# A graph network's third layer: batch norm, residual and layer norm of graphs 1 to 7 moved into the last layer, products read back on GpSimd's queue

## The chip, the cores and the metric

The kernel runs on one core of a Trainium2 chip. The metric is the device time of one execution in microseconds (us), the median of several runs. The profile is of one further execution.

The core's engines: TensorE multiplies matrices (PE in the profile; PEld is its weight load), VectorE (DVE) and ScalarE (ACT) do elementwise work, GpSimd (POOL) too, more slowly, and SyncE (SP) issues transfers. Each runs its own list of instructions in order; semaphores order them against each other. SBUF is the memory on the core, PSUM the buffer that TensorE writes.

## The reference

Eight graphs of 1024 nodes with 128 features, one adjacency matrix. Four layers, each followed by a residual and a layer norm over the features:

```python
x = _layernorm(x + _L0_gnn_ref(x, adj, ...))   # graph attention
x = _layernorm(x + _L1_gnn_ref(x, adj, ...))   # three propagation steps
x = _layernorm(x + _L2_gnn_ref(x, adj, ...))   # propagation, linear, batch norm, relu, linear, batch norm
x = _layernorm(x + _L3_gnn_ref(x, W, adj))     # attention with 4 heads of 32, masked by adj
```

The part of the third layer that matters here:

```python
h = jax.nn.relu(_batchnorm(x @ W1.T + b1, g1, be1))
out = h @ W2.T + b2
out = _batchnorm(out, g2, be2)     # mean and variance over all rows of all 8 graphs
```

The last batch norm needs the products of all graphs before it can be applied to any: per feature it is a scale and a shift. Applying it, the residual and the layer norm are then separate for each graph. All data is float32.

## The kernel before

x lies in SBUF for all graphs (keep.x_all, 128 rows by 8 tiles of 128 features a graph). The layers run one after another, each a block of its own at whose end all engines meet.

**The third layer's output stage** (`layer2_output`) has two halves. In the first, for each graph, ScalarE applies the first batch norm and relu (L1174), TensorE multiplies (L1153), VectorE adds the bias into oT (L1207) and takes statistics. Then the terms of the second batch norm are made. In the second half, for each graph: ScalarE applies them to the product, features by nodes (L1186); TensorE turns it in eight transposes (L1161); VectorE adds x (L1217) and takes statistics of eight tiles (L123, L127); GpSimd makes the reciprocal deviations (L174 to L179, a power among them); ScalarE writes the normalised x, eight tiles (L186). Two buffers for each kind let two graphs overlap.

**The last layer** (`layer3`) is attention. A graph has 32 steps, one for each head and tile of rows, 8 steps for a pair of row tiles. The order of all engines is written out by hand in `walk`, which calls each engine's `step(at, st)`; at(k) is the graph to which step k belongs, and st + STEPS means the next graph. In a step, TensorE turns the exponentials of step st (L1442, eight transposes), does a preparation group for the next graph if the table PREP has one, multiplies the scores of step st + 3 (L1459, into one of two buffers pS) and, in even steps, sums values for the pair before (L1473). VectorE first does the row minima of step st + 2 (L1583), then copies half of the turned exponentials (L1592, in three steps of four), then in a pair's turn `finish` and `statistics` of the output; ScalarE does exponentials (L1531) and copies (L1539). The scores of step st + 3 wait for the minimum of step st + 1, and the transposes of step st for the exponential of st, thus for the minimum of st.

The preparation of the next graph: GpSimd copies x into v_n (`take_x`, L1399, step 8); TensorE turns it in two groups (X, steps 10 and 11, L1427), multiplies K (12, 13) and later Q and V. K and Q are split in a high and a low part, hi_s and lo_s. SyncE stores the parts to DRAM and loads them back, stacked four times (`stack_k` in step 14, `stage_q` and `stack_q` later). All groups use one PSUM buffer, p_prep; the semaphore x_left counts when it is free again. For graph 0 there is no step before it: the groups run ahead of the steps, and its loads come straight out of hi_s and lo_s (`load_first`, then 16 loads for the second half of q, semaphore q_in1).

## Time and profile before

| | us |
|---|---|
| median of 3 runs | 1537.22 (1536.77 to 1538.16) |
| the profiled execution | 1536.33 |
| its span in the profile | 1534.5 |
| TensorE busy in the span | 1415.8 |
| VectorE / ScalarE / GpSimd busy | 1035.2 / 911.9 / 267.9 |

The third layer's output stage ends at 944.0 us of the span; the rest, to the end, is the last layer. Times of the profile are counted from the span's start. A row of the timeline is one instruction or several alike: start, length, engine, line, operation, tile written <- tile read, and in brackets how long the engine stood idle before it and what ended that. "us to landing" of a transfer is counted from its issue.

### The profile page before, as it was taken

The page shows a single profiled execution, that of the slowest core. Times are in us where ns is not written, and L with a number is a line of the kernel's source. Part 1 is how long each engine was busy: PE and PEld are TensorE (multiplying, and loading weights), DVE is VectorE, ACT ScalarE, POOL GpSimd, SP SyncE. Part 2 cuts the span into 40 slices and gives each one's busy share as a digit, 9 for nine tenths or more (in the row PEclk, how much of TensorE's full clock was granted, in tenths as well). Part 3 has the DMA queues.
Part 4 walks back from the last instruction along what each step waited for, and adds up shares of the span by engine and source line. Part 5 has one row for each costly group of instructions (what it writes and reads, how often), then busy time and mean ns, then how long its engine had stood idle before and what let it go on. Part 6 is the DMA issues. An engine that isn't in the chain of part 4 may idle for free. (4 is left out here: it accounts for less than half of the span.)

```text
span 1534.5 us, 27803 instructions
## 1 busy us (share of the span) xinstructions
PE 1415.8 (92%) x9364; PEld 1100.4 (72%) x9364; DVE 1035.2 (67%) x2095; ACT 911.9 (59%) x1667; POOL 267.9 (17%) x406
## 2 busy tenths in 40 slices
PE   6999999979999999999589853899999999999997
PEld 4788888858888888888478432666666666666665
DVE  5988888943342242332378564789888898889897
ACT  3666666652141141232423556899998898889896
POOL 1244433310010010100180022011111111111112
PEclk9999999989999999999889975899999999999999
DMA  7000000000000000000000001352533334251510
GB/s 223 1 1 1 0 0 0 0 25 1 1 0 0 0 0 0 0 0 0 13 1 1 0 0 30 101 136 70 126 90 92 90 94 126 56 144 36 145 39 15
DMA packets 39939, 63.64 MB, mean 41 GB/s; under 512 B 4896, under 2 KB 22688, under 8 KB 39840
## 3 DMA queue, kind: packets, MB, share of 16 engines
q1 hardware_dynamic: 39456, 61.56, 15.4%
q8 instruction: 59, 0.97, 0.3%
q10 hardware_dynamic: 384, 0.79, 0.2%
q14 instruction: 40, 0.33, 0.1%
HBM read 39.26 MB, written 18.87 MB: 38 GB/s over the span
## 5 line engine op out<-in xcount | busy, mean ns | idle before, releaser
L1583 DVE CUSTOM_DVE_ANT_0 l_e_s<-l_pS,keep_neg_a 128x1024 f32<-128x1024 f32 x256 | 311.9, 1219 | 32.3 <-PE l_pS L1459 24.7
L1531 ACT ACTIVATE l_e_s<-l_e_s,l_rmin 128x1024 f32<-128x1024 f32 x256 | 296.3, 1157 | 15.0 <-DVE l_rmin L1583 14.5
L1442 PEld LDWEIGHTS l_pE<-keep_ident,l_e_s 128*128 128x128 f32 x2048 | 222.0, 141 | 97.3 <-issue 86.1
L1442 PE MATMUL l_pE<-keep_ident,l_e_s 128*128 128x128 f32 x2048 | 279.7, 280 | 8.5 <-issue 5.6
L679 PE MATMUL l_ps<-graph_a2t,l_n_hi 128*128 128x512 f32 x512 | 200.9, 392 | 4.4 <-DVE l_n_lo L802 4.4
L679 PE MATMUL l_ps<-graph_a2t,l_n_lo 128*128 128x512 f32 x512 | 200.3, 391 | 0.0
L1459 PE MATMUL l_pS<-l_k,l_q 128*128 128x512 f32 x512 | 192.7, 458 | 8.2 <-DMA l_q<-l_lo_s 8.2
L1539 ACT COPY l_et<-l_pE 128x512 f32<-128x512 f32 x256 | 148.9, 582 | 36.8 <-PE l_pE L1442 34.7
L1592 DVE COPY l_et<-l_pE 128x512 f32<-128x512 f32 x192 | 132.1, 688 | 16.7 <-PE l_pE L1442 15.7
L1473 PE MATMUL l_pV<-l_et,l_v_n 128*32 128x256 f32 x2048 | 136.4, 385 | 0.0
L140 POOL TENSOR_TENSOR l_ln_ve<-l_ln_mv,l_ln_consts 128x2 f32<-128x2 f32 x64 | 12.8, 200 | 673.4 <-DVE l_ln_mv L127 673.4
L423 ACT ACTIVATE l_e_s<-l_e_s,l_rmin 128x1024 f32<-128x1024 f32 x64 | 73.7, 1152 | 86.9 <-DVE l_rmin L523 86.7
L372 PE MATMUL l_pV<-l_et,l_h_n 128*128 128x256 f32 x512 | 120.9, 379 | 1.7 <-DVE l_y L537 1.7
L679 PEld LDWEIGHTS l_ps<-graph_a2t,l_n_hi 128*128 128x128 f32 x512 | 96.7, 189 | 24.4 <-issue 4.6
L809 DVE TENSOR_TENSOR l_f_lo<-l_ps,l_f_hi 128x512 fp32r<-128x512 f32 x48 | 32.6, 691 | 116.6 <-ACT l_f_hi L761 116.6
L679 PEld LDWEIGHTS l_ps<-graph_a2t,l_n_lo 128*128 128x128 f32 x512 | 96.7, 189 | 19.8
L372 PEld LDWEIGHTS l_pV<-l_et,l_h_n 128*128 128x128 f32 x512 | 96.7, 189 | 17.1 <-issue 2.1
L1473 PEld LDWEIGHTS l_pV<-l_et,l_v_n 128*32 128x32 f32 x2048 | 53.7, 109 | 61.7 <-issue 37.7
L1459 PEld LDWEIGHTS l_pS<-l_k,l_q 128*128 128x128 f32 x512 | 80.7, 194 | 22.6 <-issue 17.5
L761 ACT ACTIVATE l_f_hi<-l_ps 128x512 fp32r<-128x512 f32 x48 | 28.0, 595 | 107.1 <-PE l_ps L679 106.9
L511 DVE TENSOR_TENSOR l_t_s<-l_pS,keep_neg_a 128x1024 f32<-128x1024 f32 x64 | 78.0, 1219 | 18.7 <-PE l_pS L359 18.4
L523 DVE CUSTOM_DVE_ANT_0 l_e_s<-l_e_s,l_t_s 128x1024 f32<-128x1024 f32 x64 | 78.4, 1225 | 0.2 <-DVE l_e_s L518 0.2
(219 smaller groups left out, 2524.9 us busy)
## 6 DMA issues: line engine op xcount, KB each, us to landing
l_k<-k_stage SPq DMA_DIRECT2D x28, 512.0 KB, 8.1
l_q<-q_stage SPq DMA_DIRECT2D x56, 256.0 KB, 5.0
keep_x_all<-in_x SPq DMA_DIRECT2D x8, 512.0 KB, 7.1
l_a_f<-in_adj SPq DMA_DIRECT2D x8, 512.0 KB, 9.4
out_x<-l_y SPq DMA_DIRECT2D x32, 128.0 KB, 1.8
k_stage<-l_hi_s SPq DMA_DIRECT2D x7, 512.0 KB, 2.6
k_stage<-l_lo_s SPq DMA_DIRECT2D x7, 512.0 KB, 3.6
q_stage<-l_hi_s SPq DMA_DIRECT2D x7, 512.0 KB, 2.6
```

The lines of the kernel that those rows point to most:

```text
L372: last = nc.tensor.matmul(pV[:, 0, :], h_n[par][:, j, :], et[ib % 2][:, j, :], start=j == 0, stop=j == NT - 1)
L423: nc.scalar.activation(e_s[:, st % 4, :], e_s[:, st % 4, :], ACT.Exp, bias=rmin[:, st:st + 1], scale=-1.0, accum_out=rsum[:, st:st + 1]).t ...
L511: nc.vector.tensor_tensor(t_s[:, st % 4, :], pS[st % 2][:].rearrange("p a b -> p (a b)"), keep.neg_a[:, st, :], ALU.mult).then_inc(s["t_do ...
L523: nc.vector.tensor_tensor_reduce(out=e_s[:, st % 4, :], in0=e_s[:, st % 4, :], in1=t_s[:, st % 4, :], scale=1.0, scalar=3e38, op0=ALU.add, ...
L679: last = nc.tensor.matmul(bank(job)[:], v[:, at:at + P], keep.a2t[:, t, n * BANK:(n + 1) * BANK], start=t == 0 and k == 0, stop=t == NT - ...
L1442: last = nc.tensor.transpose(pE[k][:, j * P:(j + 1) * P], e_s[:, st % 4, (4 * k + j) * P:(4 * k + j + 1) * P], keep.ident[:])
L1459: last = nc.tensor.matmul(pS[st % 2][:, k, :], q4[:, h, at:at + P], k4[par][:, h, k * BANK:(k + 1) * BANK], start=True, stop=True)
L1473: last = nc.tensor.matmul(pV[h * HD:(h + 1) * HD, :], v_n[par][:, j, h * HD:(h + 1) * HD], et[ib % 2][:, h, j, :], start=j == 0, stop=j == ...
L1531: nc.scalar.activation(e_s[:, st % 4, :], e_s[:, st % 4, :], ACT.Exp, bias=rmin[:, st:st + 1], scale=-1.0, accum_out=rsum[:, st // 8, st % ...
L1539: nc.scalar.copy(et[ib % 2][:, h, 0:4, i2 * P:(i2 + 1) * P], pE[0][:].rearrange("p (j i) -> p j i", i=P))\
L1583: nc.vector.tensor_tensor_reduce(out=e_s[:, st % 4, :], in0=pS[st % 2][:].rearrange("p a b -> p (a b)"), in1=keep.neg_a[:, 2 * ib + i2, :] ...
L1592: nc.vector.tensor_copy(et[ib % 2][:, h, 4:8, i2 * P:(i2 + 1) * P], pE[1][:].rearrange("p (j i) -> p j i", i=P))\
```

## The change

In the output stage only graph 0 goes through the second half, with all statistics by a new class, `GraphNorm`: VectorE takes bn_stats of eight tiles, GpSimd combines them in nine small operations, and the normalising, in place in x_all, is split (three tiles on ScalarE, five on VectorE). SyncE stores the products of graphs 1 to 7 to DRAM (o_spill) as they are made.

In the last layer, during the steps of the graph before: GpSimd issues the load of the product, 512 KB, into lo_s in step 0 (`load_z`; for graph 1 it waits until all of graph 0's loads have landed, else until Q's store has); VectorE applies the batch norm in step 3 (`affine`); TensorE turns in two groups in steps 4 and 5 (Z); VectorE adds x (`add_z`) in these and takes the statistics in step 6; GpSimd combines them after its step 6; VectorE normalises four tiles each in steps 9 and 10. `take_x` moves from step 8 to 10 and waits for the normalising, X and K move by two steps, `stack_k` from 14 to 16.

```diff
--- before.py
+++ after.py
...
+class GraphNorm:
...
+    def __init__(self, m):
+        self.stats = m.sb("gn_stats", [P, NT, 6])
...
+    def statistics(self, nc, y):
+        for t in range(NT):
+            nc.vector.bn_stats(self.stats[:, t, :], y[:, t * C:(t + 1) * C]).then_inc(self.stats_done, 1)
...
+    def pool_init(self, nc, pool):
+        for k, value in enumerate((-0.5, 1.0 / C, 0.25, EPS, -0.5)):
+            nc.gpsimd.memset(self.consts[:, k, :], value).then_inc(self.own, 1)
+        pool.wait_ge(self.own, 5)
...
+    def pool(self, nc, pool, n):
...
+        own = 5 + 8 * n
+        neg_mean, var = self.mv[:, :, 0], self.mv[:, :, 1]
...
+        def after(sem, value):
+            pool.wait_ge(sem, value)
+            pool.sem_inc(self.passed, 1)
...
+        after(self.stats_done, (n + 1) * NT)
+        nc.gpsimd.tensor_tensor(self.sums[:], self.stats[:, :, 1:3], self.stats[:, :, 4:6], ALU.add).then_inc(self.own, 1)
+        nc.gpsimd.tensor_tensor(self.diff[:], self.stats[:, :, 1], self.stats[:, :, 4], ALU.subtract).then_inc(self.own, 1)
+        after(self.own, own + 1)
+        nc.gpsimd.tensor_tensor(self.mv[:], self.sums[:], self.consts[:, 0:2, :].rearrange("p k w -> p w k"), ALU.mult).then_inc(self.own, 1)
+        after(self.own, own + 2)
+        nc.gpsimd.tensor_tensor(self.diff[:], self.diff[:], self.diff[:], ALU.mult).then_inc(self.own, 1)
+        after(self.own, own + 4)
+        nc.gpsimd.tensor_tensor(self.diff[:], self.diff[:], self.consts[:, 2, :], ALU.mult).then_inc(self.own, 1)
+        nc.gpsimd.tensor_tensor(self.rstd[:], var, self.consts[:, 3, :], ALU.add).then_inc(self.own, 1)
+        after(self.own, own + 6)
+        nc.gpsimd.tensor_tensor(self.diff[:], self.diff[:], self.rstd[:], ALU.add).then_inc(self.own, 1)
+        after(self.own, own + 7)
+        nc.gpsimd.tensor_tensor(self.rstd[:], self.diff[:], self.consts[:, 4, :], ALU.pow).then_inc(self.own, 1)
+        after(self.own, own + 8)
+        nc.gpsimd.tensor_tensor(self.shift[:], neg_mean, self.rstd[:], ALU.mult).then_inc(self.terms, 1)
...
+    def vector(self, nc, dve, y, tiles):
+        for t in tiles:
+            nc.vector.tensor_scalar(y[:, t * C:(t + 1) * C], y[:, t * C:(t + 1) * C], self.rstd[:, t:t + 1], self.shift[:, t:t + 1],
+                                    ALU.mult, ALU.add).then_inc(self.normed, 1)
...
+    def scalar(self, nc, act, y, tiles):
+        for t in tiles:
+            nc.scalar.activation(y[:, t * C:(t + 1) * C], y[:, t * C:(t + 1) * C], ACT.Identity, bias=self.shift[:, t:t + 1],
+                                 scale=self.rstd[:, t:t + 1]).then_inc(self.normed, 1)
...
+        t2["scale"], t2["shift"] = keep.o_scale, keep.o_shift
...
+        norm = GraphNorm(m)
...
+        x_0 = keep.x_all[:, 0:BC]
...
+        @block.sync
+        def _(sp):
+            for b in range(1, NB):
+                sp.wait_ge(s["o_done"], b + 1)
+                sp.dma_start(keep.o_spill[b], oT[:, b * N:(b + 1) * N]).then_inc(s["spilled"], 16)
+            sp.wait_ge(s["spilled"], 16 * (NB - 1))
...
-            over_graphs(pool, 0, 0, normalise)
+            norm.pool(nc, pool, 0)
...
             over_graphs(pe, 0, 0, product)
-            over_graphs(pe, 0, 0, turn)
+            pe.wait_ge(s["z_done"], 1)
+            for t in range(NT):
+                last = nc.tensor.transpose(pz[:, t // 4, (t % 4) * P:(t % 4 + 1) * P], z[:, t * P:(t + 1) * P], keep.ident[:])
+            last.then_inc(s["z_ps"], 1)
...
-                if behind := at(-2):
-                    b, par = behind
-                    norm.scalar(nc, act, y[:, par], keep.x_all[:, bass.ds(b * BC, BC)].rearrange("p (t c) -> p t c", c=C), b, par)
...
+            over_graphs(act, 0, 0, rectify)
             act.wait_ge(s["bn2"], 1)
-            over_graphs(act, 0, 2, second)
+            nc.scalar.activation(z[:], oT[:, 0:N], ACT.Identity, bias=keep.o_shift[:], scale=keep.o_scale[:]).then_inc(s["z_done"], 1)
+            act.wait_ge(norm.terms, 1)
+            norm.scalar(nc, act, x_0, range(0, 3))
...
-            def second(at):
-                b, par = at(0)
-                dve.wait_ge(s["z_ps"], b + 1)
-                norm.wait_slot(dve, b)
-                nc.vector.tensor_tensor(y[:, par].rearrange("p t c -> p (t c)"), flat(pz[par]), keep.x_all[:, bass.ds(b * BC, BC)], ALU.add)\
-                    .then_inc(s["y_done"], 1)
-                dve.wait_ge(s["y_done"], b + 1)
-                norm.vector(nc, dve, y[:, par], b, par)
...
+            over_graphs(dve, 0, 0, evacuate)
             dve.wait_ge(s["stats"], NB * HALVES)
             batch_norm_terms(nc, dve, stats2[:], l2.p2[:, 1:2], l2.p2[:, 2:3], t2, (s["own2"], s["var2"], s["rstd2"]), 0, s["bn2"])
-            over_graphs(dve, 0, 0, second)
+            dve.wait_ge(s["z_ps"], 1)
+            nc.vector.tensor_tensor(x_0, flat(pz), x_0, ALU.add).then_inc(s["y_done"], 1)
+            dve.wait_ge(s["y_done"], 1)
+            norm.statistics(nc, x_0)
+            dve.wait_ge(norm.terms, 1)
+            norm.vector(nc, dve, x_0, range(3, NT))
...
-    X, K, V, Q = range(4)
-    PREP = {10: (X, 0), 11: (X, 1), 12: (K, 0), 13: (K, 1), 20: (Q, 0), 21: (Q, 1), 22: (V, 0), 23: (V, 1)}
+    X, K, V, Q, Z = range(5)
+    PREP = {4: (Z, 0), 5: (Z, 1), 12: (X, 0), 13: (X, 1), 14: (K, 0), 15: (K, 1), 20: (Q, 0), 21: (Q, 1), 22: (V, 0), 23: (V, 1)}
...
+    BEFORE = sum(kind == Z for kind, _ in ORDER)
...
+        z = as_f32(lo_s[:])
...
-                if st == 14 and (later := at(st + STEPS)):
+                if st == 16 and (later := at(st + STEPS)):
                     stack_k(later[0], later[1])
...
+            for name in ("x_ps", "x_left"):
+                pool.sem_inc(s[name], BEFORE)
             norm.pool_init(nc, pool)
+            graph_norm.pool_init(nc, pool)
...
             def take_x(b, par):
 
                 if not isinstance(b, int) or b > 1:
                     pool.wait_ge(s["v_ps"], (b - 1) * PAIRS + CREDIT["v_ps"])
+                    pool.sem_inc(s["passed"], 1)
+                if not isinstance(b, int) or b > 0:
+                    pool.wait_ge(graph_norm.normed, b * NT)
+                    pool.sem_inc(s["passed"], 1)
                 nc.gpsimd.tensor_copy(v_n[par][:].rearrange("p t c -> p (t c)"), keep.x_all[:, bass.ds(b * BC, BC)]).then_inc(s["x_cur"], 1)
 
+            def load_z(b, par):
+                if isinstance(b, int) and b == 1:
+                    pool.wait_ge(s["q_in1"], FIRST_LOADS)
+                    for h in range(NH):
+                        pool.wait_ge(s[f"first{h}"], 16 * 2 * 4)
+                else:
+                    pool.wait_ge(s["q_out"], 32 * (b - 1))
+                    pool.sem_inc(s["passed"], 1)
+                pool.dma_start(z, keep.o_spill[bass.ds(b, 1)].rearrange("o p n -> p (o n)")).then_inc(s["z_in"], 16)
             def step(at, st):
-                if st == 8 and (later := at(STEPS)):
+                if st == 0 and (later := at(st + STEPS)):
+                    load_z(later[0], later[1])
+                if st == 10 and (later := at(st + STEPS)):
                     take_x(later[0], later[1])
                 if (behind := at(st - 14)) and behind[2] % 8 == 7:
                     n, v = behind[0] * PAIRS + behind[2] // 8, behind[2] // 8
                     norm.pool(nc, pool, y[:, v % 2], y[:, v % 2], n, v % 2)
+                if st == 6 and (later := at(st + STEPS)):
+                    graph_norm.pool(nc, pool, later[0] - 1)
...
+                if kind == Z and n == 0:
+                    pe.wait_ge(s["z_done"], b)
...
-                    if j == 0:
+                    if (kind, n) == (X, 0):
                         pe.wait_ge(s["x_cur"], b + 1)
                     free(pe, "x_left", b * NP + j)
...
-                if kind == X:
+                if kind == Z:
+                    for t in range(4):
+                        at = (4 * n + t) * P
+                        last = nc.tensor.transpose(pX[:, t * P:(t + 1) * P], z[:, at:at + P], keep.ident[:])
+                elif kind == X:
                     for t in range(4):
...
-                if st in PREP and (later := at(st + STEPS)):
+                if st in PREP and PREP[st][0] != Z and (later := at(st + STEPS)):
                     prepare(later[0], later[1], *PREP[st])
...
+            def affine(b, par):
+                dve.wait_ge(s["z_in"], 16 * b)
+                dve.sem_inc(s["passed"], 1)
+                nc.vector.tensor_scalar(z[:], z[:], keep.o_scale[:], keep.o_shift[:], ALU.mult, ALU.add).then_inc(s["z_done"], 1)
+            def add_z(b, par, n):
+                dve.wait_ge(s["x_ps"], b * NP + ORDER.index((Z, n)) + 1)
+                dve.sem_inc(s["passed"], 1)
+                x_half = keep.x_all[:, bass.ds(b * BC + n * BANK, BANK)]
+                nc.vector.tensor_tensor(x_half, p_prep[:], x_half, ALU.add).then_inc(s["x_left"], 1)
...
-                if st in PREP and (later := at(st + STEPS)):
-                    prepare(later[0], later[1], *PREP[st])
-
-            for kind, n in ORDER:
+                if later := at(st + STEPS):
+                    x_g = keep.x_all[:, bass.ds(later[0] * BC, BC)]
+                    if st == 3:
+                        affine(later[0], later[1])
+                    elif st in PREP and PREP[st][0] == Z:
+                        add_z(later[0], later[1], PREP[st][1])
+                    elif st == 6:
+                        done(dve, "x_left", later[0] * NP + BEFORE)
+                        dve.sem_inc(s["passed"], 1)
+                        graph_norm.statistics(nc, x_g)
+                    elif st in (9, 10):
+                        dve.wait_ge(graph_norm.terms, later[0])
+                        dve.sem_inc(s["passed"], 1)
+                        graph_norm.vector(nc, dve, x_g, range(4 * (st - 9), 4 * (st - 8)))
+                    elif st in PREP:
+                        prepare(later[0], later[1], *PREP[st])
...
+        keep.o_scale, keep.o_shift = m.sb("o_scale", [P, 1]), m.sb("o_shift", [P, 1])
+        keep.o_spill = nc.dram_tensor("o_spill", (NB, P, N), F32, kind="Internal").ap()
```

## Rows read from the trace of the kernel before

**Rows 1.** Stretches: length; PE, PEld, DVE, ACT, POOL busy (instructions); PE clock; DMA; GB/s

```profile
899.00:944.90 45.90, 15.48 (x64) 12.69 (x64) 27.22 (x137) 34.42 (x72) 17.61 (x32) 0.50 0.00 0
944.90:949.70 4.80, 4.74 (x12) 2.96 (x13) 0.22 (x1) 1.77 (x3) 1.17 (x3) 0.50 0.00 0
1030.00:1100.00 70.00, 69.83 (x620) 48.34 (x618) 62.49 (x125) 63.48 (x117) 9.43 (x18) 1.00 0.39 99
```

**Rows 2.** Timeline, output stage's second half: start, length, engine, line, operation, count

```profile
899.09 2.37 ACT L1186 ACTIVATE l2o_r_f<-l_hT,l2p_bn_shift,l2p_bn_scale 128x1024 f32<-128x1024 f32 x2 [9.38 <-DVE l2p_bn_shift L1095]
...
903.65 1.64 DVE L123 BATCH_NORM_STATS2 l2o_ln_stats<-l2o_r_f 128x6 f32<-128x128 f32 x8
...
905.91 0.20 POOL L174 TENSOR_TENSOR l2o_ln_ve<-l2o_ln_mv,l2o_ln_consts 128x8 f32<-128x8 f32 x1 [7.43 <-DVE l2o_ln_mv L127]
...
906.36 1.65 POOL L177 TENSOR_TENSOR l2o_ln_rstd<-l2o_ln_ve,l2o_ln_consts 128x8 f32<-128x8 f32 x1
...
940.86 3.18 ACT L186 ACTIVATE keep_x_all<-l2o_r_f,l2o_ln_shift,l2o_ln_rstd 128x128 f32<-128x128 f32 x8 [1.01 <-POOL l2o_ln_shift L179]
```

**Rows 3.** DMA issues of the whole span: tiles, queue, count, KB each, us to landing

```profile
l_k<-k_stage SPq DMA_DIRECT2D x28, 512.0 KB, 8.1
...
k_stage<-l_hi_s SPq DMA_DIRECT2D x7, 512.0 KB, 2.6
...
l_q<-l_lo_s SPq DMA_DIRECT2D x12, 64.0 KB, 2.0
l_w_f<-in_L_gnn_W SPq DMA_DIRECT2D x1, 512.0 KB, 4.0
```

**Rows 4.** Timeline, graph 0 of the last layer, VectorE and SyncE's queue

```profile
971.92 0.69 DVE L1592 COPY l_et<-l_pE 128x512 f32<-128x512 f32 x1
...
974.24 5.02 SPq L1312 DMA_DIRECT2D l_q<-l_lo_s  x8
```

**Rows 5.** Timeline, graph 1 of the last layer, VectorE and TensorE

```profile
1039.68 1.22 DVE L1583 CUSTOM_DVE_ANT_0 l_e_s<-l_pS,keep_neg_a 128x1024 f32<-128x1024 f32 x1
...
1041.42 1.23 DVE L1583 CUSTOM_DVE_ANT_0 l_e_s<-l_pS,keep_neg_a 128x1024 f32<-128x1024 f32 x1
...
1041.97 0.71 PE L1459 MATMUL l_pS<-l_k,l_q 128*128 128x512 f32 x2
...
1045.39 1.23 DVE L1583 CUSTOM_DVE_ANT_0 l_e_s<-l_pS,keep_neg_a 128x1024 f32<-128x1024 f32 x1 [0.27 <-PE l_pS L1459]
...
1053.97 0.60 PE L1427 MATMUL l_p_prep<-keep_ident,l_v_n 128*128 128x128 f32 x4
...
1054.32 0.71 PE L1459 MATMUL l_pS<-l_k,l_q 128*128 128x512 f32 x2
...
1054.96 1.07 PE L1473 MATMUL l_pV<-l_et,l_v_n 128*32 128x256 f32 x16
...
1055.51 1.22 DVE L1583 CUSTOM_DVE_ANT_0 l_e_s<-l_pS,keep_neg_a 128x1024 f32<-128x1024 f32 x1
...
1058.67 1.02 PE L1434 MATMUL l_p_prep<-l_xT,keep_w_qkv 128*128 128x512 f32 x2
...
1060.09 1.07 PE L1473 MATMUL l_pV<-l_et,l_v_n 128*32 128x256 f32 x16
...
1061.09 1.09 PE L1442 MATMUL l_pE<-keep_ident,l_e_s 128*128 128x128 f32 x8
```

**Rows 6.** Lines L518 and L1053: min/median/max in ns, first and last start

```profile
L518 DVE TENSOR_SCALAR l_e_s<-l_t_s x64: 684/692/2856, 21.1 to 305.2; 128x1024 f32<-128x1024 f32 x64
...
L1053 DVE TENSOR_SCALAR l2h_spread<-keep_ident,l_dinv x8: 272/274/1130, 771.8 to 774.6; 128x128 f32<-128x128 f32 x8
```

**Rows 7.** Timeline of GpSimd in graph 1 of the last layer

```profile
1031.08 0.61 POOL L146 TENSOR_TENSOR l_y<-l_y,l_ln_rstd 128x256 f32<-128x256 f32 x1 [0.18 <-POOL l_ln_rstd L143]
...
1047.79 1.04 POOL L1399 COPY l_v_n<-keep_x_all 128x1024 f32 x1 [0.26 <-PE l_pV L1473]
```

**Rows 8.** Line L1342, the 28 loads of k

```profile
DMA to landing us min/median/max: 4.8/8.1/11.6
```

More of the change, by code:

```diff
@@ L187, in scalar @@
                                  scale=self.rstd[:, slot, t:t + 1]).then_inc(self.normed, 1)
+class GraphNorm:
+    def __init__(self, m):
+        self.stats = m.sb("gn_stats", [P, NT, 6])
+        self.sums, self.mv, self.consts = m.sb("gn_sums", [P, NT, 2]), m.sb("gn_mv", [P, NT, 2]), m.sb("gn_consts", [P, 5, NT])
+        self.diff, self.rstd, self.shift = (m.sb(f"gn_{n}", [P, NT]) for n in ("diff", "rstd", "shift"))
+        self.stats_done, self.own, self.terms = m.sem("gn_stats_done"), m.sem("gn_own"), m.sem("gn_terms")
+        self.normed, self.passed = m.sem("gn_normed"), m.sem("gn_passed")
+    def statistics(self, nc, y):
[35 more added lines that the diff above has]
+                                 scale=self.rstd[:, t:t + 1]).then_inc(self.normed, 1)
@@ L1155, in product, with rectify @@
                 last.then_inc(s["o_ps"], 1)
-            def turn(at):
-                b, par = at(0)
-                pe.wait_ge(s["z_done"], b + 1)
-                for t in range(NT):
-                    last = nc.tensor.transpose(pz[par][:, t // 4, (t % 4) * P:(t % 4 + 1) * P], z[:, par, t * P:(t + 1) * P], keep.ident[:])
-                last.then_inc(s["z_ps"], 1)
             over_graphs(pe, 0, 0, product)
-            over_graphs(pe, 0, 0, turn)
+            pe.wait_ge(s["z_done"], 1)
+            for t in range(NT):
+                last = nc.tensor.transpose(pz[:, t // 4, (t % 4) * P:(t % 4 + 1) * P], z[:, t * P:(t + 1) * P], keep.ident[:])
+            last.then_inc(s["z_ps"], 1)
         @block.scalar
         def _(act):
-            def rectify(b, par):
+            def rectify(at):
+                b, par = at(0)
                 if not isinstance(b, int) or b >= 2:
@@ L1201, in _, with evacuate @@
                                  (s["own1"], s["var1"], s["rstd1"]), k, s["bn1"])
-            def first(at):
+            def evacuate(at):
                 b, par = at(0)
@@ L1481, in turn_out @@
                     pe.wait_ge(s["turned_left"], b * PAIRS + ib)
-                last_graph = isinstance(b, int) and b == NB - 1
-                done(pe, "x_left", (b + 1) * NP + (0 if last_graph else sum(st < 8 * ib + 16 for st in PREP)))
+                left = NB - 1 - b if isinstance(b, int) else NB
+                later = range(0, min(left, 2) * STEPS, STEPS)
+                done(pe, "x_left", (b + 1) * NP + sum(first + st < 8 * ib + 16 for first in later for st in PREP))
                 for i2 in range(2):
@@ L1498, in step @@
                     attend(behind[0], behind[1], behind[2] // 8, ATTEND[behind[2] % 8])
-            done(pe, "x_left", 0)
-            for kind, n in ORDER:
+            done(pe, "x_left", BEFORE)
+            for kind, n in ORDER[BEFORE:]:
                 prepare(0, 0, kind, n)
```

35 lines of the change are left out of this document (10 added, 25 removed).

## The prediction

> **What bounds the kernel now.** I read the busy time by stage first, then the timelines around the two places that the diff touches. The page's shares are averages over stages with different limits, so the reader should go by stage [rows 1]: from 899.0 to 944.9, the second half of the third layer's output stage, TensorE is busy 15.5 of 45.9 us, VectorE 27.2 and ScalarE 34.4. None is full: a ring through all four engines sets the time. From 1030 to 1100, the last layer, TensorE is busy 69.83 of 70 us, VectorE 62.49, ScalarE 63.48: there TensorE's queue is the limit, and VectorE has about 7 us spare in a graph of 70. The change takes work out of a stage that runs alone and puts seven eighths of it under a TensorE that is full.
>
> **What leaves.** The old stretch runs from the first affine at 899.09 to the end of ScalarE's last eight at 940.86 + 3.18 = 944.04: 44.95 us for eight graphs [rows 2]. Graph 0 alone remains. Its affine, transposes, residual and eight statistics end at 903.65 + 1.64 = 905.3, as now [rows 2]. Then GpSimd's nine operations: eight small ones of 0.20 us, of which three run beside another, and the power, 1.65 us for 128x8 [rows 2]; with 0.08 between dependent ones about 3.6 us, so 909.0. ScalarE starts 0.2 later and does three tiles at 3.18 / 8 = 0.40 [rows 2]: 910.4; VectorE's five tiles end there too. Saved: 944.04 - 910.4 = 33.6 us. TensorE begins the last layer 0.9 after 944.04 [rows 1, 2], behind GpSimd's credits; two more of these may cost 0.2. **Gain 33.4 us**, plus or minus 1. The seven stores of 512 KB on SyncE's queue follow the evictions of the first half, which is over at 899; such a store lands in 2.6 us [rows 3], under graph 0, and 9 us of delay would be needed before they counted. TensorE's clock at the start of the last layer is at half now (0.50 from 944.9 to 949.7 [rows 1]) and stays so, since the engine is as idle before it.
>
> **What comes: graph 0 of the last layer, a wait that happens once.** VectorE does the affine of graph 1 in step 3 of graph 0, and waits there for the read back. GpSimd may issue that read only when all loads out of lo_s have landed, since the product goes into lo_s. The last of these are SyncE's eight, issued one after another from 974.24 for 5.02 us and landing 2.0 after issue: about 980.7 [rows 3, 4]. The read of 512 KB takes 4.0 us by the one load of that size that runs nearly alone (2.6 for a store; 8.1 the median of four loads together [rows 3]); with GpSimd's issue I say 4.3, so 985.0. VectorE gets to the affine at 971.92 + 0.60 = 972.5 [rows 4]. **VectorE stands 12.5 us.** Queued behind it are the row minima of steps 4 and on; for these wait ScalarE's exponentials and, through the two score buffers, TensorE, which itself waits in step 4 for the affine. Nothing else moves, so the whole wait counts. Bounds: 10.8 (2.6 us) to 16.6 (8.4 us). After it TensorE starts at half clock, as it did after its idle time at the layer's start, where the first 4.8 us ran at 0.50 [rows 1]. That, and 5.7 us of new VectorE work (below) in a stretch where VectorE already sets the pace, give 4.2 more, laid out step by step until TensorE has caught up with its own queue. **Graph 0: 16.7 us**, from 13.4 (only the wait and TensorE's part) to 22.
>
> A rule on this transfer: the Trainium skill, page "DMA: Bandwidth & Descriptors", section "Anatomy of one DMA", puts a read issued from GpSimd at about 2.0 us plus the bytes over 436 GB/s, which would be 3.2 us for 512 KB and the sum 1 us lower. No row here has a transfer from GpSimd's queue.
>
> **What comes: graphs 1 to 6, each time.** TensorE: two groups of four transposes. Such a group (X) holds the scores back by 0.35 us and 0.07 for the change between them [rows 5]: 0.42, so 0.85 a graph. VectorE: the affine on 128x1024, 0.60 to the next start by the tensor_scalar of 684 to 692 ns [rows 6] plus some 0.1 for two scalar operands: 0.7; two residual adds of 128x512 out of PSUM, at the 0.69 of a copy of that shape less 0.08 of overlap [rows 4]: 1.2; eight statistics 1.64 [rows 2]; eight tensor_scalar on 128x128 at 272 to 274 ns [rows 6]: 2.2. **5.7 us on VectorE, all in steps 3 to 10.** There its spare time is not the 7 us of the whole graph: from the minimum at 1039.68 to that at 1055.51, 15.83 us, it idles about 0.95, in four pieces like the 0.27 before 1045.39 [rows 5]. New length 15.83 - 0.95 + 5.7 = 20.6, so the minimum in step 11 starts at 1060.3. The normalising in step 10 ends there as well; GpSimd's copy of x takes 1.04 [rows 7], with 0.25 for two hand-overs: x is ready at 1061.55. TensorE needs it in step 12 (X was in step 10, and is moved with K by two). Then 0.35 for X, 0.64 for scores, 1.00 for the sums [rows 5]: step 13's transposes start at 1063.5. Now they start at 1061.09, of which 0.42 is an X group and 1.42 - 0.64 = 0.78 a K group that will be behind them [rows 5]: 1059.9 without. **3.6 us a graph**, 0.85 of them TensorE's own. The least is 0.85, when the spare steps between the engines hide the rest; the most is 5.7 + 0.85 = 6.6. I take 3.6 and not the least, since a minimum later than 1.1 us stops TensorE: the scores at 1041.97 need the minimum that starts at 1039.68 and ends at 1040.9 [rows 5].
>
> Edits at nothing: GpSimd's statistics chain of 3.6 us (steps 6 to 9) lies under two steps of VectorE at 1.74 (1039.68 to 1041.42 [rows 5]) and more; if that cover is gone, VectorE waits in step 9, with up to 1 us. K goes to SyncE two steps later, but its loads (8.1 us [rows 3]) have some 28 us until the next graph. The read back in later graphs: GpSimd reaches step 0 when it has finished step 29's work, at 1031.69 [rows 7], and VectorE needs the data at 1041.42: 9.7 us, against 4.0 alone, beside 1 MB of q that SyncE loads at the same moment. Together they are 1.5 MB; four loads of 512 KB, 2 MB, take 8.1. I take it as hidden with 2 us to spare.
>
> **Sum:** -33.4 + 16.7 + 6 x 3.6 = +4.9 us. Span 1534.5 to 1539.4; the profiled execution is 1.83 us longer than its span, 1536.33, and the median of the runs 0.89 above it: 1537.22 + 4.9 = **1542**.
>
> **The rivals.**
> First, the buffers (two for scores, four for e_s) absorb VectorE's extra work, and each graph pays TensorE's part or little more. For it: TensorE is the one that is full over 70 us. Against: the 0.95 us of spare in those very steps. -33.4 + 13.4 + 6 x 0.85 = -14.9: 1522 at the least, and 1535 with 2.5 a graph and 16.7 for graph 0. This ends faster.
> Second, slower on top of the forecast: the read back is late in every graph. It decides from 9.7 us after issue. The slowest load of k took 11.6 us to land [rows 8]; at that VectorE stands 1.9 us more a graph, 11 in six: 1553, and with 5 us 1572. Beside it stands a rule of the Trainium skill, page "SBUF — State Buffer", section "Who interferes with whom": a VectorE operation in a mode that uses both port pairs shuts GpSimd out. The trace fits it in the other direction: a tensor_scalar of layer 0 takes 692 ns in the median and up to 2856 [rows 6]. Around step 0 VectorE has only minima and copies out of PSUM, so by that rule too the read starts at once.
> Third, the whole 6.6 is exposed in each graph: -33.4 + 16.7 + 39.6 = +22.9, 1560; from 4.8 a graph it is 1549.
> Fourth, the first read is not late, because it needn't wait for the last loads: 12.5 less, 1530. Only the order in the code speaks on this, and it says that it waits.
>
> **How the numbers follow.** Forecast (2.5 to 4.8 us a graph, 1535 to 1549): 0.47. First rival 0.22, second 0.16, third 0.10, fourth 0.05. The range 1526 to 1556 leaves out the lowest quarter of the first rival (0.06), half of the second (0.08) and the top of the third (0.03). Within 0.2% of 1537.2, about what a measurement can tell from no change, is 1534.1 to 1540.3: 0.18 of the forecast's case and 0.02 of the first rival, 0.20. Faster: 0.20 of the first rival and the fourth, 0.25. Slower: 0.55.
>
> **What the profile of the changed kernel would show.** TensorE's first work of the last layer at about 911.5, not 944.9. In graph 0 one wait of VectorE's affine of some 12 us that ends with a transfer, and TensorE at half clock behind it. In later graphs the affine without a wait; VectorE without idle time from step 3 to 11; TensorE waiting there, before X in step 12 above all; a graph 3.6 us longer than the 70 of before. I am wrong if graphs get under 1.7 or over 5 us longer, or if the affine waits in later graphs too.

## The result, and the profile after it

The kernel after takes **1554.78 us** (median; 1553.55 to 1555.82), the kernel before 1536.99 (1536.38 to 1538.16): a ratio of **1.0114**, with a 95% interval of 1.0097 to 1.0132, so it is 17.8 us slower. The forecast was 1542, in a range of 1526 to 1556. The profiled execution's span is 1551.9 us, against 1534.5.

First the output stage. This is the timeline of the kernel after, with the line of GpSimd's chain that starts and ends it, the two engines that normalise graph 0, and TensorE's first work of the last layer (start, length, engine, line, operation, count, idle time before and its releaser):

```profile
905.00 0.21 POOL L222 TENSOR_TENSOR l2o_gn_sums<-l2o_gn_stats 128x16 f32<-128x16 f32 x1 [7.00 <-DVE l2o_gn_stats L205]
...
908.71 0.20 POOL L236 TENSOR_TENSOR l2o_gn_shift<-l2o_gn_mv,l2o_gn_rstd 128x8 f32<-128x8 f32 x1 [0.18 <-POOL l2o_gn_rstd L234]
908.95 1.26 ACT L245 ACTIVATE keep_x_all<-keep_x_all,l2o_gn_shift,l2o_gn_rstd 128x128 f32<-128x128 f32 x3 [9.09 <-POOL l2o_gn_shift L236]
908.95 1.37 DVE L240 TENSOR_SCALAR keep_x_all<-keep_x_all,l2o_gn_rstd,l2o_gn_shift 128x128 f32<-128x128 f32 x5 [4.13 <-POOL l2o_gn_shift L236]
911.57 1.12 PE L1499 MATMUL l_p_prep<-keep_ident,keep_x_all 128*128 128x128 f32 x4 [9.69 <-POOLq L1438]
```

The stage that ended at 944.9 [rows 1, 2] ends at 911.57: 33.4 us earlier. So the gain is there, and more than it has been lost behind it. Graph 0 of the last layer, same view:

```profile
941.27 5.02 SPq L1356 DMA_DIRECT2D l_q<-l_lo_s  x8
948.37 0.80 POOL L1461 DMA_DIRECT2D l_lo_s<-o_spill  x1 [36.23 <-DMA l_q<-l_lo_s]
952.23 0.81 DVE L1655 TENSOR_SCALAR l_lo_s<-l_lo_s,keep_o_scale,keep_o_shift 128x1024 f32<-128x1024 f32 x1 [14.25 <-DMA l_lo_s<-o_spill]
952.96 1.22 DVE L1668 CUSTOM_DVE_ANT_0 l_e_s<-l_pS,keep_neg_a 128x1024 f32<-128x1024 f32 x1
953.10 1.12 PE L1496 MATMUL l_p_prep<-keep_ident,l_lo_s 128*128 128x128 f32 x4 [14.34 <-DVE l_lo_s L1655]
```

VectorE stands 14.25 us at the affine and TensorE 14.34 behind it. Of graph 1, where [rows 5] showed the kernel before, here are the places that matter:

```profile
1023.52 1.21 DVE L1668 CUSTOM_DVE_ANT_0 l_e_s<-l_pS,keep_neg_a 128x1024 f32<-128x1024 f32 x1
...
1025.26 0.80 DVE L1655 TENSOR_SCALAR l_lo_s<-l_lo_s,keep_o_scale,keep_o_shift 128x1024 f32<-128x1024 f32 x1
...
1036.18 0.66 PE L1514 MATMUL l_pE<-keep_ident,l_e_s 128*128 128x128 f32 x4 [1.42 <-DVE l_et L1677]
...
1043.29 1.11 DVE L240 TENSOR_SCALAR keep_x_all<-keep_x_all,l_gn_rstd,l_gn_shift  x4
1044.31 1.22 DVE L1668 CUSTOM_DVE_ANT_0 l_e_s<-l_pS,keep_neg_a 128x1024 f32<-128x1024 f32 x1
1044.66 1.03 POOL L1450 COPY l_v_n<-keep_x_all 128x1024 f32 x1 [6.17 <-DVE keep_x_all L240]
1045.45 0.69 DVE L1677 COPY l_et<-l_pE 128x512 f32<-128x512 f32 x1
1046.20 0.66 PE L1514 MATMUL l_pE<-keep_ident,l_e_s 128*128 128x128 f32 x4 [0.91 <-DVE l_et L1677]
1046.69 0.60 PE L1499 MATMUL l_p_prep<-keep_ident,l_v_n 128*128 128x128 f32 x4
```

The affine has no wait: the read back was in time. TensorE's longer waits all have one name, VectorE's copy at L1677, which empties the second bank of turned exponentials (`pE[1]`). The last wait is followed at once by X at 1046.69, although GpSimd's copy of x had ended at 1045.69.

To measure a graph I take the starts of VectorE's reciprocal, which it does once in eight steps, in steps 17 and 25 of a graph and in steps 1 and 9 of the next. So there are four octets to a graph, and the third (steps 1 to 9) and the fourth (9 to 17) hold the new work. The rows of the kernel after, over one graph:

```profile
985.11 0.20 DVE L1683 RECIPROCAL l_rinv<-l_rsum 128x8 f32<-128x8 f32 x1
1004.37 0.20 DVE L1683 RECIPROCAL l_rinv<-l_rsum 128x8 f32<-128x8 f32 x1
1020.13 0.20 DVE L1683 RECIPROCAL l_rinv<-l_rsum 128x8 f32<-128x8 f32 x1
1038.93 0.20 DVE L1683 RECIPROCAL l_rinv<-l_rsum 128x8 f32<-128x8 f32 x1
1059.92 0.20 DVE L1683 RECIPROCAL l_rinv<-l_rsum 128x8 f32<-128x8 f32 x1
```

```
us between reciprocals      four octets of a graph      a graph   graphs with a jump   last graph   first reciprocal
before                      19.7  15.8  15.9  18.5       69.82     74.06, 73.43         67.15        1000.86
after                       19.5  15.8  18.8  21.0       74.97     81.20, 79.18         66.87         985.11
```

The loop's body holds two graphs, so two of the seven stretches hold its jump back. A plain graph has become 5.15 us longer, of it 2.9 in the third octet (the affine, the two adds, the statistics) and 2.45 in the fourth (the normalising). Up to the first reciprocal the kernel is 15.75 ahead, so graph 0 cost 33.4 - 15.75 = 17.6. The sum of the trace: -33.4 + 17.6 + 6 x 5.15 + 2.6 (the jumps: 2.0 and 0.6 beyond 5.15) - 0.3 (the last, which has no new work) = +17.4, the difference of the spans.

The stretches of those two octets (length; PE, PEld, DVE, ACT, POOL busy; PE clock; DMA; GB/s), first of the kernel after, then of the kernel before:

```profile
1020.10:1038.90 18.80, 17.14 (x156) 11.79 (x155) 18.14 (x42) 15.02 (x27) 5.28 (x13) 1.00 0.24 54
1038.90:1059.90 21.00, 19.55 (x166) 13.39 (x164) 18.29 (x41) 17.29 (x32) 3.10 (x5) 1.00 0.12 45
```

```profile
1036.30:1052.20 15.90, 15.90 (x149) 10.91 (x147) 14.85 (x33) 14.81 (x27) 3.10 (x5) 1.00 0.19 42
1052.20:1070.70 18.50, 18.40 (x159) 12.64 (x158) 16.13 (x35) 16.83 (x31) 2.07 (x4) 1.00 0.17 65
```

Where TensorE was full, VectorE now is in the third octet. In the fourth no engine is, which is the puzzle that the runs below settle.

### The profile page after: what moved, and what is told of

The parts are those of the page before. It is cut to its first block and busy times, and to the rows that moved or that the text cites. A ratio compares the mean times of both kernels' runs of the same rounds, so it can differ in the third digit from the quotient of the medians.

```text
span 1551.9 us, 27825 instructions
## 1 busy us (share of the span) xinstructions
PE 1414.3 (91%) x9364; PEld 1094.8 (71%) x9364; DVE 1049.8 (68%) x2106; ACT 882.3 (57%) x1599; POOL 280.9 (18%) x460
## 5 line engine op out<-in xcount | busy, mean ns | idle before, releaser
L1514 PE MATMUL l_pE<-keep_ident,l_e_s 128*128 128x128 f32 x2048 | 285.7, 280 | 29.0 <-DVE l_et L1677 21.7
L1677 DVE COPY l_et<-l_pE 128x512 f32<-128x512 f32 x192 | 131.9, 687 | 10.9 <-PE l_pE L1514 10.2
L736 PEld LDWEIGHTS l_ps<-graph_a2t,l_n_lo 128*128 128x128 f32 x512 | 96.7, 189 | 19.8
L1531 PEld LDWEIGHTS l_pS<-l_k,l_q 128*128 128x128 f32 x512 | 81.0, 194 | 21.9 <-issue 15.9
L568 DVE TENSOR_TENSOR l_t_s<-l_pS,keep_neg_a 128x1024 f32<-128x1024 f32 x64 | 78.0, 1218 | 17.4 <-PE l_pS L416 17.2
```

The source lines that it names most:

```text
L568: nc.vector.tensor_tensor(t_s[:, st % 4, :], pS[st % 2][:].rearrange("p a b -> p (a b)"), keep.neg_a[:, st, :], ALU.mult).then_inc(s["t_do ...
L736: last = nc.tensor.matmul(bank(job)[:], v[:, at:at + P], keep.a2t[:, t, n * BANK:(n + 1) * BANK], start=t == 0 and k == 0, stop=t == NT - ...
L1514: last = nc.tensor.transpose(pE[k][:, j * P:(j + 1) * P], e_s[:, st % 4, (4 * k + j) * P:(4 * k + j + 1) * P], keep.ident[:])
L1531: last = nc.tensor.matmul(pS[st % 2][:, k, :], q4[:, h, at:at + P], k4[par][:, h, k * BANK:(k + 1) * BANK], start=True, stop=True)
L1677: nc.vector.tensor_copy(et[ib % 2][:, h, 4:8, i2 * P:(i2 + 1) * P], pE[1][:].rearrange("p (j i) -> p j i", i=P))\
```

## The experiments

The theory after the traces: a sum of costs, namely the one wait of graph 0, VectorE's new work at the pace of its own queue, nothing for TensorE's new transposes, nothing for the read back later on. The rivals stand with each run.

**Graph 1's product into a buffer of its own.** v_n[1] is free during graph 0, so this read need not wait for the loads out of lo_s.

```diff
-                if isinstance(b, int) and b == 1:
-                    pool.wait_ge(s["q_in1"], FIRST_LOADS)
-                    for h in range(NH):
-                        pool.wait_ge(s[f"first{h}"], 16 * 2 * 4)
-                else:
+                if not (isinstance(b, int) and b == 1):
                     pool.wait_ge(s["q_out"], 32 * (b - 1))
-                pool.dma_start(z, keep.o_spill[bass.ds(b, 1)].rearrange("o p n -> p (o n)")).then_inc(s["z_in"], 16)
+                pool.dma_start(z_of(b), keep.o_spill[bass.ds(b, 1)].rearrange("o p n -> p (o n)")).then_inc(s["z_in"], 16)
```

z_of(1) is v_n[1], and lo_s for the other graphs, in the affine and the transposes too.

> Graph 1's product is read into v_n[1], which nothing uses in graph 0 before step 10, so its load need not wait for the loads out of lo_s; everything else is as in the changed kernel (1554.8). If the one wait of 14.25 us in graph 0 counts in full, with the half clock behind it, this takes 14 to 16 us: 1539 to 1541, and graphs 1 to 6 stay at 75.0 us each. Rival: another wait of graph 0 takes its place (the loads of q for its second half, scores of step 16), and the time stays above 1548.

Measured: 1539.66 (1536.87 to 1540.36), ratio to before 1.0017 [1.0007, 1.0027], 15.1 under the kernel after. Its affine of graph 1, by the timeline, has no wait:

```profile
941.33 0.81 DVE L1655 TENSOR_SCALAR l_v_n<-l_v_n,keep_o_scale,keep_o_shift 128x1024 f32<-128x1024 f32 x1
```

From TensorE's start of the layer to the first reciprocal it takes 60.15 us, against 73.54 in the kernel after and 55.90 before: 13.4 of graph 0's 17.6 are this wait and its wake, 4.25 are the new work, which costs 5.15 in a plain graph. Plain graphs stay at 74.96. The two profiled executions are 13.5 apart: beside the 13.4, the graphs with a jump back of the loop take 1.9 less and the layer starts 1.8 later. So 13.4 is what this wait is shown to cost, and the medians' 15.1 hold some of these spreads. The later experiments build on this variant where they say so.

**Without the normalising.** VectorE leaves out its two groups of four operations on each of graphs 1 to 7, and only signals.

```diff
-                        graph_norm.vector(nc, dve, x_g, range(4 * (st - 9), 4 * (st - 8)))
+                        dve.sem_inc(graph_norm.normed, 4)
```

> VectorE's eight normalising operations of a graph in steps 9 and 10 of the last layer are left out (x of graphs 1 to 7 stays without its layer norm there). If VectorE's queue sets the pace in steps 3 to 11, their 2.2 us come off every graph: 75.0 to 72.8, and 7 x 2.2 = 15 in all, 1539. If TensorE's own groups or GpSimd's chain set it, under 3 in all.

Measured: 1543.1 in one execution, 11.7 less, where 15 were expected. Plain graphs take 73.06 in place of 74.97, octets 19.5, 15.8, 18.8, 19.0: 1.9 us a graph come back for 2.2 us of work, all in the fourth octet. Graph 0 gives nothing back that shows (73.58 us from TensorE's start to the first reciprocal, against 73.54), where the expectation had counted it as the seventh.

**Without TensorE's new transposes**, those of the product.

```diff
                 if kind == Z:
-                    for t in range(4):
-                        at = (4 * n + t) * P
-                        last = nc.tensor.transpose(pX[:, t * P:(t + 1) * P], z[:, at:at + P], keep.ident[:])
+                    pe.sem_inc(s["x_ps"], 1)
+                    return
```

> TensorE's eight transposes of the product are left out (VectorE adds what p_prep holds). If VectorE sets the pace: 0 to 2 us in all, graphs stay at 74.5 to 75. If TensorE's part counts in full beside it, 0.85 a graph: 6 in all, graphs at 74.1.

Measured: 1554.04 in one execution, plain graphs 74.95, octets as in the kernel after. The 0.85 us that TensorE has more are worth nothing where VectorE sets the pace.

**The read back on SyncE's queue** instead of GpSimd's, at the same step.

```diff
-                pool.dma_start(z, keep.o_spill[bass.ds(b, 1)].rearrange("o p n -> p (o n)")).then_inc(s["z_in"], 16)
+                sp.dma_start(z, keep.o_spill[bass.ds(b, 1)].rearrange("o p n -> p (o n)")).then_inc(s["z_in"], 16)
```

> The product's load is issued by SyncE, in its step 0, under the same waits, in place of GpSimd. If GpSimd's queue itself costs nothing, 1553 to 1556, with graph 0's wait between 13 and 14.5 us. If GpSimd's queue is a cause (it holds up its own statistics, or its descriptors come late), 3 us or more less. SyncE reaches its step 0 some 2 us later than GpSimd, so a small wait of VectorE in later graphs is possible: at most 1 us each.

Measured: 1556.26 in one execution, at the upper edge of what was expected. Graph 0's wait is 12.5 us, under the expected 13 to 14.5, and here three later affines wait as well, 4.0 us together, as the waits of this run from 915 on show (total, times, longest):

```profile
DVE l_lo_s L1655 <- DMA l_lo_s<-o_spill: 16.5, 4, 12.5
```

Its graphs take 75.0 to 77.3 us where they have no jump. GpSimd's queue is not what costs; it is if anything the better place.

**The moved steps alone**, in the kernel before.

```diff
-    PREP = {10: (X, 0), 11: (X, 1), 12: (K, 0), 13: (K, 1), 20: (Q, 0), 21: (Q, 1), 22: (V, 0), 23: (V, 1)}
+    PREP = {12: (X, 0), 13: (X, 1), 14: (K, 0), 15: (K, 1), 20: (Q, 0), 21: (Q, 1), 22: (V, 0), 23: (V, 1)}
-                if st == 14 and (later := at(st + STEPS)):
+                if st == 16 and (later := at(st + STEPS)):
-                if st == 8 and (later := at(STEPS)):
+                if st == 10 and (later := at(STEPS)):
```

> The kernel before with one part of the change alone: the preparation of X and K sits in steps 12 to 15 instead of 10 to 13, GpSimd's copy of x in step 10 instead of 8, the stacking of K in step 16 instead of 14. Nothing is added. The theory that the 5.15 us a graph come from the work that VectorE gains in steps 3 to 10 expects no change here: 1537 within 3 us, graph periods of 69.8 us as before. The rival, that a part of the 5.15 us comes from the later places of X and K (their copies then fall beside the second octet's finish, and K is stacked later), expects 1 to 2 us a graph: 1543 to 1549.

Measured: 1539.72 in one execution; plain graphs 70.05, octets 19.5, 15.8, 15.9, 19.0. The places of X and K cost 0.5 in the fourth octet and give 0.2 back in the first: 0.25 a graph. The span is 3.4 us longer than that of the kernel before: 0.9 of it lie ahead of this layer (its first TensorE work is at 945.90, not 944.96), 1.4 between there and the first reciprocal (57.32 in place of 55.90), 1.0 in the graphs. That stretch varies by itself (54.93 and 55.90 in two executions of the same last layer, the first of them in the next run), so how much of the 1.4 the places cost is not shown. The rival falls, but it owns a small part of the 5.15.

**The shorter output stage with the last layer of before.** The third layer's batch norm, residual and layer norm of graphs 1 to 7 are left out.

> The output stage of the kernel after (graph 0 alone is finished, the products of graphs 1 to 7 are written to memory) with the last layer of the kernel before. It leaves out the third layer's batch norm, residual and layer norm of graphs 1 to 7 altogether, so it is the gain alone without what is added to the last layer. The prediction's first term expects TensorE's start of the last layer 33.4 us earlier and all of it kept: 1537 - 33.4 = 1503.6, within 2 us, with the graph periods of before (69.8 us, 67.15 for the last). The rival, that the last layer of before gives a part back on its own when it starts early (clock, or the memory queue with the seven writes), expects over 1507.

Measured: 1507.46 in one execution, some 4 us over the 1503.6 and outside its 2 us; it reaches the rival's 1507. TensorE starts the layer at 913.41, 31.6 earlier and not 33.4. The first reciprocal is at 968.34, 32.5 before that of the kernel before; plain graphs take 69.87, the last 67.17. The missing part is in the two graphs with a jump: 75.5 and 75.1 in place of 74.06 and 73.43, 3.1 more, with a loop body that has not one instruction changed. The first term holds within the spread of these starts; the last layer does give a part back, at the jumps, and whether clock or memory queue has to do with it is not shown. The jump's cost stands below.

**GpSimd normalises**, on the own-buffer variant.

```diff
+        nc.gpsimd.tensor_tensor(y_t, y_t, self.rstd[:, :, None].broadcast_to([P, NT, C]), ALU.mult).then_inc(self.own, 1)
+        nc.gpsimd.tensor_tensor(y_t, y_t, self.shift[:, :, None].broadcast_to([P, NT, C]), ALU.add).then_inc(self.normed, NT)
-                        graph_norm.vector(nc, dve, x_g, range(4 * (st - 9), 4 * (st - 8)))
```

> The variant with graph 1's own buffer (1539.7), and GpSimd in place of VectorE multiplies and adds the 128 x 1024 rows of x in two operations (an estimate of 2.4 us each from 0.61 us for 128 x 256), then copies x as before. VectorE is freed of 2.2 us a graph. The theory that VectorE's sum of work in each octet sets the pace expects what leaving the normalising out gave, 1.9 us a graph and 11.7 in all: 1528, within 2 us. The rival, that what counts is when the chain through terms, normalised rows and the copy of x ends (4.9 us of GpSimd's instead of 2.2 beside VectorE's other work), or that the two engines slow each other, expects 1535 or more, and TensorE waiting for the copy of x in step 12.

Measured: 1543.43 (1541.6 to 1544.63), ratio 1.0037 [1.0023, 1.0052]: slower than the variant it is built on, with 2.2 us less work on VectorE. Its timeline in graph 1 shows why; GpSimd and VectorE together:

```profile
1024.76 1.90 POOL L242 TENSOR_TENSOR keep_x_all<-keep_x_all,l_gn_rstd 128x1024 f32 x1 [0.27 <-POOL l_gn_shift L236]
...
1025.15 1.53 DVE L1695 TENSOR_TENSOR l_rinv<-l_rinv,keep_has_edge 128x8 f32<-128x8 f32 x1
1026.85 1.90 POOL L245 TENSOR_TENSOR keep_x_all<-keep_x_all,l_gn_shift 128x1024 f32 x1 [0.19 <-POOL keep_x_all L242]
1026.97 0.42 DVE L1701 TENSOR_TENSOR l_y<-l_p_prep,l_rinv 128x256 f32<-128x256 f32 x1 [0.28 <-DVE l_rinv L1695]
1027.53 1.49 DVE L1707 TENSOR_TENSOR l_y<-l_y,keep_x_all 128x256 f32<-128x256 f32 x1
1028.92 1.03 POOL L1463 COPY l_v_n<-keep_x_all 128x1024 f32 x1 [0.18 <-POOL keep_x_all L245]
```

Beside GpSimd's first operation VectorE's multiplication on 128x8, both of whose inputs are in SBUF, takes 1.53 us instead of 0.17 and ends when GpSimd's does (1026.68 and 1026.66); the add of two SBUF rows beside the second takes 1.49 instead of 0.43. The one in between, out of PSUM, keeps its 0.42, though GpSimd works beside it. All six graphs from graph 1 to 6 show the same (1.53 to 1.54 and 1.49 to 1.55). The 2.2 us freed are taken by 2.4 us of standing. x was not late: its copy ends at 1029.95, before step 12. So of the rival's two reasons the second is what happened, and only in one direction: VectorE is slowed, GpSimd's two operations take 1.90 each time. TensorE's wait is again the one for VectorE's copy: 21.6 us in 16 waits, against 18.5 in 21 without this edit. The Trainium skill, page "SBUF — State Buffer", section "Who interferes with whom", says that a VectorE instruction with two SBUF inputs contends with a GpSimd instruction that reads SBUF; these rows agree.

**ScalarE takes two more copies**, steps 3 and 7, on the own-buffer variant. The copy out of pE[1] is VectorE's, except in the steps of BOTH.

```diff
-    BOTH = range(1, STEPS, 4)
+    BOTH = sorted([*range(1, STEPS, 4), 3, 7])
```

> The variant with graph 1's own buffer (1539.7), and ScalarE in place of VectorE takes the copies out of the second bank of turned exponentials in steps 3 and 7 as well (it took those of steps 1, 5, 9 ...). VectorE is freed of two copies of 0.66 us each graph, in the octet in which it has 18.1 us of work in 18.8; ScalarE has 15.0 us there and takes 1.4 more. The theory of VectorE's sum expects 0.86 x 1.32 = 1.1 us a graph, some 7 to 8 us in all: 1532. The rival, that the order of the copy and the row minimum on VectorE's queue behind the added work is what costs, and not the sum, expects no more than 2 us here, as the copies of the other steps stay where they are: 1538 or more.

Measured: 1532.26 (1530.04 to 1532.89), ratio 0.9963 [0.9949, 0.9977]. Octets 19.5, 15.8, 17.6, 21.0: 1.2 us come back in the third for 1.32 moved, nothing in the fourth.

**Two more again**, steps 10 and 11.

```diff
-    BOTH = range(1, STEPS, 4)
+    BOTH = sorted([*range(1, STEPS, 4), 3, 7, 10, 11])
```

> The variant with graph 1's own buffer in which ScalarE takes the second copies of steps 3, 7, 10 and 11 (those of 1, 5, 9, 13 ... it had). Steps 3 and 7 alone gave 1532.3 and an octet of 17.6 in place of 18.8 us. In steps 9 to 11 the trace shows VectorE without a gap through the finish of a pair, two groups of four normalised tiles, row minima and copies, while ScalarE waits 1.05 and 1.21 us for row minima. If VectorE's own queue in these steps is what the normalising costs, two copies of 0.68 us taken out of it give back most of 1.36 us of each of six graphs, in the octet of 21.0 us alone: 1524 to 1526. The rival, that this octet is held by the chain of X and K in steps 12 to 15 and only seems to be by VectorE (its sum is 18.3 of 21.0 us), expects no change against 1532.3.

Measured: **1524.6** (1524.27 to 1525.98), ratio **0.9921** [0.9907, 0.9934]: 30 us under the kernel after and 13 under the kernel before. Octets 19.5, 15.8, 17.6, 19.8. This answers the puzzle of the fourth octet: it is not the chain of X and K, nor VectorE's sum over the octet (18.29 of 21.0), but the three steps 9 to 11, in which VectorE's queue has hardly a gap (0.28 and 0.15 us). TensorE's waits for the copy at L1677 from 915 on, in the own-buffer variant, with steps 3 and 7 moved, and with all four moved (total, times, longest):

```profile
PE l_pE L1514 <- DVE l_et L1677: 18.5, 21, 1.4
```

```profile
PE l_pE L1514 <- DVE l_et L1677: 11.2, 16, 0.9
```

```profile
PE l_pE L1514 <- DVE l_et L1677: 1.0, 2, 0.8
```

Not all of it is gained. With the copies a part of the waiting has gone over to ScalarE (1.3 us in 3 waits with steps 3 and 7 moved), as a line of the same last run shows:

```profile
PE l_pE L1514 <- ACT l_et L1612: 7.4, 11, 1.0
```

A plain graph still takes 72.64 us here, 2.8 more than before. In its third octet TensorE is nearly full again (columns as above):

```profile
1005.35:1022.96 17.61, 17.23 (x161) 12.28 (x159) 16.95 (x42) 15.61 (x30) 5.10 (x12) 1.00 0.27 62
```

**The same four copies in the kernel before.**

> The kernel before, in which ScalarE takes the second copies of steps 3, 7, 10 and 11 too, as in the fastest variant (1524.6). It tells whether that division of copies is worth something without the work that the change adds to VectorE. In the kernel before an octet of 15.8 us has 15.9 us of TensorE's work, so the theory that VectorE's load makes the copies count expects nothing there and at most 1 us in the octet of 18.5 us: 1537 within 3 us, or slightly slower where ScalarE falls behind. The rival, that the division was badly chosen in both kernels, expects the gain that it brought behind the change, 15 us: 1522.

Measured: 1537.29 (1536.6 to 1538.86), ratio 1.0003 [0.9993, 1.0012]; plain graphs 69.83. The division of the copies makes no difference in the kernel before. It counts only with the work that the change adds.

**The kernel after once more**, for the jumps.

> The kernel after once more, unchanged, to see what its loop's jumps back cost. In its first trace the graphs with a jump took 81.20 and 79.18 us against 74.97 for the others, 6.2 and 4.2 more; in the kernel before 4.2 and 3.6, with the last layer of before behind a shorter output stage 5.6 and 5.2, in the own-buffer variant 4.3 and 4.2. The theory that a kernel's code fixes the price expects 6.2 and 4.2 again within 0.2. The rival, that it differs from one execution to the next, expects other values, from 3.6 to 6.2.

Measured: 1554.47 in one execution; plain graphs 74.96, graphs with a jump 80.32 and 79.45, that is 5.4 and 4.5 beyond a plain one, where the first trace had 6.2 and 4.2. So the same code pays different prices in two executions. Over the traces of this case it is 3.5 to 4.3 us in the kernels with the output stage of before, 5.2 and 5.6 with the shorter output stage alone, and 4.1 to 6.3 in those with the whole change (GpSimd's normalising aside, where standing adds to it). Something of it goes with the kernel, too, and not with what the loop holds.

## Why the prediction came out as it did

**What bounds the kernel**: right. TensorE was full in the last layer, VectorE had 0.95 us to spare in the steps concerned.

**The gain, 33.4**: right, 33.39 between these two traces. Other traces start the layer at 911.6 to 914.0 with the change and at 945.0 to 946.7 without, so it is known to about 1.5 us, and that it came out to the tenth is luck.

**Graph 0, 12.5 for the wait and 16.7 in all**: 14.25 and 17.6, within the bounds of 10.8 to 16.6 and 13.4 to 22. Measured from TensorE's start, VectorE came to the affine 1.1 earlier than worked out and the last loads landed 1.1 later; the read took 3.9 from its issue to the affine, not 4.3. From its issue to landing it took 3.7 alone on the queues, and in later graphs, beside SyncE's loads of q, 6.8 in the median. By the Trainium skill, page "DMA: Bandwidth & Descriptors", section "Anatomy of one DMA", 3.2 is the estimate for a transfer of this size; this trace has 0.5 more for the one that ran alone. TensorE came back at half clock, as the stretches of the kernel after show (columns as above):

```profile
952.20:956.00 3.80, 2.90 (x12) 2.60 (x13) 3.77 (x6) 1.28 (x3) 0.00 (x0) 0.50 0.00 0
956.00:960.00 4.00, 3.79 (x28) 3.02 (x27) 3.41 (x9) 3.77 (x6) 0.00 (x0) 0.98 0.01 2
```

The own-buffer run shows the wait as the cause: without it graph 0 is 13.4 shorter, and 4.25 remain, close to the 4.2 that were put behind the wait. How these divide between the clock and VectorE's work is not shown.

**VectorE's 5.7 us and the stretch of 20.6**: right in sum. The pieces are 0.80 for the affine, 0.68 an add, 1.63 for the statistics, 1.11 for each half of the normalising. From the minimum at 1023.52 to that at 1044.31 it is 20.79. Two small misses nearly cancel: from start to start the pieces are 5.5 (0.72, 1.21, 1.55 and 2.04), and of the 0.95 us of idle time, all of which was to be used up, the 0.28 and 0.15 at the end of a pair stayed.

**3.6 us a graph: this step failed.** The measured 5.15 is above the 2.5 to 4.8 of the forecast's case, in that of the third rival ("from 4.8 a graph"), and over the 5 at which I said that I would be wrong. The prediction went from VectorE's queue to TensorE's by way of x: the minimum in step 11 starts, GpSimd's copy ends, X starts at 1061.55, which is 1045.39 on this trace's scale (16.16 earlier, by the two first minima). X started at 1046.69, yet x was ready at 1045.69. What TensorE had to get past was the second half of the exponentials that it turns in that step. There is one bank pE[1], and it is emptied by VectorE's copy of the step before, which stands behind the normalising and behind the row minimum: 1044.31, then 1045.45, then 1046.14, and TensorE goes on at 1046.20. Thus 1.3 us more, and 3.6 + 1.3 is 4.9. I had looked at what the added work feeds (x) and at the score buffers, and had not asked what else VectorE's queue does for TensorE. X itself does not wait, where the prediction had TensorE waiting "before X in step 12 above all". The run with steps 10 and 11 moved fits this: with two copies elsewhere the octet gives 1.2 us back, and the wait for VectorE's copy is gone. That run also takes as much time off VectorE's queue, and none gave pE[1] a second bank, so the bank as such is read from the trace's releaser and not shown by a run of its own. By parts, the 5.15 are 2.9 for affine, adds and statistics (in the third octet VectorE's busy time grows by 3.3, from 14.85 to 18.14, and its idle time shrinks by 0.4), 1.9 for the normalising, 0.5 less 0.2 for the places of X and K.

**TensorE's own 0.85**, which I counted within the 3.6: nothing, by the run without the transposes. That holds for the kernel after, where VectorE sets the pace.

**Edits at nothing.** The seven stores, GpSimd's chain and the late K cost nothing that shows, save the 0.25 of the places. The read back is hidden in graphs 2 to 7, so the second rival falls; its margin is small, since with SyncE issuing it three affines did wait. The fourth rival falls with graph 0's wait. The first, that the buffers absorb VectorE's work, is refuted by 5.15 where it had 0.85 to 2.5.

**Not foreseen at all**: 2.6 us more at the two jumps (2.0 in the second trace of the same kernel, so a part of it is chance). With them the sum closes: the forecast of +4.9, 0.9 more in graph 0, 6 x 1.55 = 9.3 in the graphs, 2.6 at the jumps and 0.3 less in the last make 17.4, the difference of the spans. The direction came out as forecast, the size only inside the wide range.

What stays open is why a jump costs 3.5 to 6.3 us; no run here took it apart.

## What to carry to other kernels

Work that moves under a full engine is priced on the queue of the engine that gets it, step by step: list everything which that queue does for the full engine, not just what the new work itself feeds, and find the single buffer among them. When an engine's queue gets denser, the old division of small work between it and its neighbour is to be made anew; here four of the 24 copies that VectorE had in a graph turned a kernel that was 3 us behind into one that is 13 ahead. And a buffer lent for a first use should be checked for who still reads it: another that was free at that moment was worth 15 us.

## What was not expected of the hardware

In the run with GpSimd's normalising, VectorE's operations with both inputs in SBUF stood still beside GpSimd's operation on 128x1024 in SBUF (0.17 us became 1.53, 0.43 became 1.49), and the one with an input in PSUM did not (0.42). The jump back of a loop costs between 3.5 and 6.3 us on this kernel and is not the same from one execution to the next. At both jumps of the kernel after, TensorE and ScalarE stand idle for 2.1 to 2.3 us that nothing in the trace ends. At the first jump, the one that costs 6.2, the same holds for VectorE before its first minimum of the new round, and TensorE then waits once more for VectorE's copy:

```profile
1172.89 1.23 DVE L1668 CUSTOM_DVE_ANT_0 l_e_s<-l_pS,keep_neg_a 128x1024 f32<-128x1024 f32 x1 [5.72 <-issue]
...
1174.79 1.12 PE L1514 MATMUL l_pE<-keep_ident,l_e_s 128*128 128x128 f32 x4 [2.29 <-DVE l_et L1677]
```

At the second, which costs 4.2, VectorE's idle time is ended by TensorE's scores:

```profile
1327.53 1.22 DVE L1668 CUSTOM_DVE_ANT_0 l_e_s<-l_pS,keep_neg_a 128x1024 f32<-128x1024 f32 x1 [4.20 <-PE l_pS L1531]
```

A read of 512 KB issued by GpSimd, alone, landed after 3.7 us, and after 6.8 in the median where four loads of q were under way.
